# Reordered sums, an earlier first product and more GpSimd adds in the last block of a quantized feed-forward layer

### What is the reference?

```
h   = relu(concat([x, mean_over_rows(x), cond, cond]) @ W.T + b)       # x: 4 x 1024 x 512
q1  = quant_uint8(h);  w1q = quant_int8(w1)                            # one scale for h, one per row of w1
h2  = relu(q1 @ w1q.T + quant(b1))                                     # 2048 wide
q2  = quant_uint8(h2); w2q = quant_int8(w2)
out = x + q2 @ w2q.T + quant(b2)                                       # 512 wide
```

### Which lines change?

Four things. (1) Sum 3 of the first half for block 7 is made in block 7 after bias "5a" and no longer in block 6; sum 3 of the second half follows bias "5b" and no longer "5a". (2) The first product of a folded block waits for "m11a" of the folded block before, the last reader of its bank, and no longer for "m11b". (3) GpSimd's four row adds of block 6 wait for the sums (4, first half), (2, second), (4, second) and (3, second) of block 7; so far the first waited for all four of the first half and the others for all eight. (4) In block 7 GpSimd adds the piece "m11b" too, as its fifth; VectorE adds two pieces instead of three.

```diff
+        POOL_PIECES = [("m12a", 0, slice(0, D)), ("m12b", 1, LAST), ("m22a", 2, LAST), ("m22b", 3, LAST),
+                       ("m11b", 1, FIRST)]
-        LAST_PIECES = [("m11b", 1, FIRST), ("m21a", 2, FIRST), ("m21b", 3, FIRST)]
-        LAST_TAKES = ("m12a", "m12b", "m22a", "m22b")
+        LAST_PIECES = [("m21a", 2, FIRST), ("m21b", 3, FIRST)]
+        def sums_to(n, i, h):
+            order = (((1, 0), (2, 0), (4, 0), (1, 1), (2, 1), (4, 1), (3, 0), (3, 1)) if n - 1 in FOLDED else
+                     ((1, 0), (2, 0), (4, 0), (3, 0), (1, 1), (2, 1), (4, 1), (3, 1)))
+            return 8 * FOLDED.index(n) + order.index((i, h)) + 1
...
-            for n in (NB - 2, NB - 1):
-                for j in ROWS[n]:
-                    sp.wait_ge(summed, rows_to(n, j))
-                    store_part(n, j, LAST if n == NB - 1 and j > 0 else slice(0, D))
+            for j in ROWS[NB - 2]:
+                sp.wait_ge(summed, rows_to(NB - 2, j))
+                store_part(NB - 2, j, slice(0, D))
+            for i, (_, j, cols) in enumerate(POOL_PIECES):
+                sp.wait_ge(summed, rows_to(NB - 1) + i + 1)
+                store_part(NB - 1, j, cols)
             for i, (_, j, cols) in enumerate(LAST_PIECES):
                 sp.wait_ge(last_added, i + 1)
                 store_part(NB - 1, j, cols)
...
-                        if r == 3 and n + 2 in FOLDED and n + 1 in FOLDED:
-                            pool.wait_ge(hs_ready, 8 * FOLDED.index(n + 2) + 4)
-                        elif n + 1 in FOLDED:
-                            pool.wait_ge(hs_ready, 8 * FOLDED.index(n + 1) + (4 if r == 0 else 8))
+                        if n + 1 in FOLDED:
+                            pool.wait_ge(hs_ready, sums_to(n + 1, *((4, 0), (2, 1), (4, 1), (3, 1))[r]))
...
+            n = NB - 1
+            pool.wait_ge(xres_landed[n % 2], 16 * (n // 2 + 1))
+            for name, j, cols in POOL_PIECES:
+                at = n % SLOTS * WC + j * D
+                xs = x_res[:, at + cols.start:at + cols.stop]
+                pool.wait_ge(fold_taken, takes_to(n, name))
+                pool.tensor_tensor(xs, xs, OUT_ROWS[n % 2][:, j, cols], ALU.add).then_inc(summed, 1)
...
-                    pe.wait_ge(fold_taken, takes_to(FOLDED[FOLDED.index(n) - 1], "m11b"))
+                    pe.wait_ge(fold_taken, takes_to(FOLDED[FOLDED.index(n) - 1], "m11a"))
...
-                pe.wait_ge(hs_ready, sums + 5)
+                pe.wait_ge(hs_ready, sums_to(n, 1, 1))
...
-                pe.wait_ge(hs_ready, sums + 6)
+                pe.wait_ge(hs_ready, sums_to(n, 2, 1))
...
-                pe.wait_ge(hs_ready, sums + 7)
+                pe.wait_ge(hs_ready, sums_to(n, 4, 1))
...
-                pe.wait_ge(hs_ready, sums + 8)
+                pe.wait_ge(hs_ready, sums_to(n, 3, 1))
...
-                if n == NB - 1 and row > 0 and cols == FIRST:
+                if n == NB - 1 and (row, cols) in [(j, c) for _, j, c in LAST_PIECES]:
...
                 bias(n, "5a", F5[0], b2_over)
                 if not plain:
+                    sum_of(n, 3, 0)
+                bias(n, "5b", F5[1], b2_over)
+                if not plain:
                     sum_of(n, 3, 1)
-                bias(n, "5b", F5[1], b2_over)
...
                 result(n, "c22b", "7b", 3, LAST, F1[1], FV[1], "k5b")
-                if more:
-                    sum_of(n + 1, 3, 0)
                 result(n, "c11b", "2b", 1, FIRST, F2[1], F2[1], "k1b")
```

More of the change, by code:

```diff
@@ L515, in _ @@
             sp.wait_ge(stored[0], 16 * (SLOTS - 1 + TJ))
-            sp.wait_ge(stored[1], 16 * (SLOTS - 1 + TJ + len(LAST_PIECES)))
+            sp.wait_ge(stored[1], 16 * (SLOTS - 1 + len(POOL_PIECES) + len(LAST_PIECES)))
         @block.gpsimd
@@ L603, in _ @@
                 fill(hid_words[1], i, hid_filled)
-            for n in BY_POOL:
+            for n in BY_POOL[:-1]:
                 pool.wait_ge(xres_landed[n % 2], 16 * (n // 2 + 1))
@@ L875, in folded @@
                 hs = HS[n % 2]
-                sums = 8 * FOLDED.index(n)
                 def part2(i, a, b, to, start=False):
@@ L1419, in sum_of @@
                 t1, t2, t3, t4 = (a[:, at, :] for a in HS[n % 2])
-                count = 8 * FOLDED.index(n) + 4 * h
                 if i == 1:
@@ L1426, in sum_of @@
                 elif i == 2:
-                    dve.wait_ge(hs_ready, count + 1)
+                    dve.wait_ge(hs_ready, sums_to(n, 1, h))
                     dve.tensor_tensor(t2, a11, t1, ALU.subtract).then_inc(hs_ready, 1)
                 elif i == 4:
-                    dve.wait_ge(hs_ready, count + 2)
+                    dve.wait_ge(hs_ready, sums_to(n, 2, h))
                     dve.tensor_tensor(t4, a12, t2, ALU.subtract).then_inc(hs_ready, 1)
```

### Where does the old version spend its time?

The page is one execution under the profiler, slowest core; times in us unless marked ns, Lnnn a source line. Parts: engine busy times, 40 slices in busy tenths (PEclk is TensorE's granted clock), DMA queues, the critical chain, the costliest instruction groups (busy, mean ns, idle before and its releaser), DMA issues.

```text
span 318.1 us, 4844 instructions
## 1 busy us (share of the span) xinstructions
PE 310.0 (97%) x1667; PEld 196.9 (62%) x1667; DVE 272.5 (86%) x605; ACT 207.8 (65%) x380; POOL 118.5 (37%) x100
## 2 busy tenths in 40 slices
PE   6999999999999999999999999999999999999994
PEld 6878888888776544444444444444458548647784
DVE  1689888997986699999999999989999597598976
ACT  2535875597386996366666655089959959986820
POOL 1067426624541499993090000450601400600135
PEclk9999999999999999999999999999999999999998
DMA  6999999999983369896992043060899996995815
GB/s 222 203 245 229 222 224 235 241 246 369 277 198 66 70 264 44 307 414 259 412 420 97 1 142 124 2 242 23 336 353 416 408 412 181 409 409 195 319 62 204
DMA packets 51960, 75.57 MB, mean 238 GB/s; under 512 B 20424, under 2 KB 35552, under 8 KB 47200
## 3 DMA queue, kind: packets, MB, share of 16 engines
q1 hardware_dynamic: 51744, 74.99, 78.5%
q10 hardware_dynamic: 192, 0.28, 0.4%
HBM read 45.89 MB, written 25.17 MB: 223 GB/s over the span
## 4 chain that ended last, share of the span: by engine, by line
PE 90%; DVE 6%; issue 2%; DMA 1%; ACT 1%; DVEq 0%
PE bank L643 28%; PE bank L768 21%; PE bank L870 17%; PE bank L881 12%; PE bank L740 7%; DVE hidden L1270 2%; PE bank L755 2%; DMA x_in<-in_x_dram 1%; PE bank L638 1%; DVE bank L1447 1%; PE bank L634 1%; PE bank L750 1%; PE bank L707 1%; DVE bank L1457 0%; DVE steps L1463 0%
## 5 line engine op out<-in xcount | busy, mean ns | idle before, releaser
L1270 DVE TENSOR_SCALAR_CACHE_REDUCE hidden<-bank,qb,hmax 128x512 f32<-128x512 f32 x62 | 47.4, 810 | 6.2 <-PE bank L768 3.8
L535 POOL TENSOR_TENSOR x_lo<-hidden,x_hi 128x512 fp32r<-128x512 f32 x28 | 35.4, 1292 | 46.0 <-ACT x_hi L961 46.0
L624 POOL TENSOR_TENSOR pool_r<-pool_r,steps 128x512 f32<-128x512 f32 x16 | 20.1, 1273 | 77.9 <-DVE steps L1463 38.1
L643 PE MATMUL bank<-x_hi,cw_hi 128*128 128x512 f32 x128 | 48.4, 394 | 0.2 <-ACT x_hi L961 0.2
L643 PE MATMUL bank<-x_lo,cw_hi 128*128 128x512 f32 x128 | 48.4, 390 | 0.0
L643 PE MATMUL bank<-x_hi,cw_lo 128*128 128x512 f32 x128 | 48.4, 389 | 0.0
L1290 DVE CUSTOM_DVE_ANT_0 hidden<-hidden,bank,hmax 128x512 f32<-128x512 f32 x66 | 45.9, 743 | 0.2
L1093 ACT ACTIVATE w_t<-hidden,s_quant 128x512 uint8<-128x512 f32 x56 | 36.4, 720 | 11.7 <-PE bank L870 11.7
L870 PE MATMUL bank<-w_t 128*128 128x512 f16 x192 | 41.9, 379 | 0.0
L1093 ACT ACTIVATE pool_q<-hidden,s_quant 128x512 uint8<-128x512 f32 x63 | 39.1, 711 | 0.2
L768 PE MATMUL bank<-pool_r,pool_q 128*128 128x512 f16 x144 | 36.3, 379 | 0.0
(11 more groups left out here) (170 smaller groups left out, 542.1 us busy)
## 6 DMA issues: line engine op xcount, KB each, us to landing
hidden_spill<-hidden SPq DMA_DIRECT2D x16, 1024.0 KB, 10.4
hidden<-hidden_spill SPq DMA_DIRECT2D x16, 1024.0 KB, 12.0
x_in<-in_x_dram SPq DMA_DIRECT2D x32, 256.0 KB, 7.0
pool_r<-in_x_dram SPq DMA_DIRECT2D x8, 1024.0 KB, 6.2
pool_q<-in_L_ffn_w_dram SPq DMA_DIRECT2D x7, 1024.0 KB, 10.2
out_dram<-pool_r SPq DMA_DIRECT2D x6, 1024.0 KB, 10.0
pool_r<-in_L_cond_W_dram SPq DMA_DIRECT2D x2, 1024.0 KB, 9.9
out_dram<-pool_r SPq DMA_DIRECT2D x5, 256.0 KB, 2.0
```

The costliest lines, as they stand in the source:

```text
L535: pool.tensor_tensor(x_lo[:, n % 2, k, :], x_t[:, k, :], x_hi[:, n % 2, k, :].bitcast(F32), ALU.subtract).then_inc(lo_ready, 1)
L624: pool.tensor_tensor(xs, xs, OUT_ROWS[n % 2][:, j, :], ALU.add).then_inc(summed, 1)
L643: return pe.matmul(REL[ot][:, :], w[:, k, ot * P:(ot + 1) * P], v[:, n % 2, k, :], start=(k == 0 and w is cw_hi and v is x_hi), stop=(k == ...
L1270: dve.tensor_scalar(hidden[:, at:at + TB], y_bank[:, :], qb1[:, ft:ft + 1], hmax[:, ft:ft + 1], ALU.add, ALU.max, accum_out=hmax[:, ft:ft ...
```

### How fast was the old version?

| what | before |
|---|---|
| median of 3 runs (lowest, highest) | 320.47 us (319.92 to 322.45) |
| the profiled execution, its own time | 319.93 us |
| its span | 318.1 us |
| TensorE busy | 310.0 us, 97% |
| VectorE busy | 272.5 us, 86% |
| ScalarE busy | 207.8 us, 65% |
| GpSimd busy | 118.5 us, 37% |
| chain that ended last, share by engine | PE 90%, DVE 6%, issue 2%, DMA 1%, ACT 1% |

### Faster or slower?

New time over old: 0.9951, so close to no change.

The changed kernel took 318.43 us (median of 9 runs) beside 319.92 us for the kernel before on the same chip (9 runs): a ratio of 0.9951, 95% interval 0.9936 to 0.9966, so about 1.6 us less by the ratio and 1.5 by the medians; the ratio leaves out one slow run of the changed kernel (323.92 us). The forecast was 319.5 us with a range from 318.6: the direction was right, the gain was larger than forecast, and the median lies just under the range. Part of the distance is the base: the sum started from 320.47 us, the median of three runs, and nine runs gave 319.92.

A forecast was written before the change was run, and what follows sets the result against it. The prediction took TensorE's nearly unbroken work in blocks 6 and 7, then VectorE's last add, to set the end. Closing the 0.73 us gap and shortening VectorE's tail gave 320.47 - 0.95, about 319.5 us, range 318.6 to 320.6.

The forecast's parts named there:

- The gap between the blocks: TensorE between blocks 6 and 7: waiting for "m11a" instead of "m11b" closes the 0.73 us of idle time.
- the bracket's 0.73 us: TensorE's idle time between blocks 6 and 7, 0.73 us, which the prediction took off its end at 314.12.
- VectorE's tail: End of block 7: with the "m11b" add on GpSimd, last product to last add takes about 1.0 us, before 1.24.
- The last store follows as before: End of kernel: last add about 0.95 us sooner, at 314.4, with the last store following it as before.
- GpSimd must keep up: GpSimd's rows of block 6 end near 309, its fifth piece near 313.4, ahead of VectorE's last add.
- The rival, that the row adds hold out VectorE's sums: Block 7: overlaps cost over 2 us beyond the slack, about 321.6 us; slower by over 1% given 0.03.
- VectorE's idle time ahead of the result of product 3a: Block 7: with product 3a ending near 308.2, about 0.55 us of the 1.28 us idle time stays as slack.

### Why was the prediction too cautious?

The prediction added up two terms, 0.73 us for TensorE's gap between blocks 6 and 7 and some 0.24 us for one add fewer on VectorE, about 0.95 us in all. The kernel became about 1.6 us faster (318.43 us beside 319.92, ratio 0.9951, interval 0.9936 to 0.9966). Measured in one profile of each kernel, from a common point near the end of block 6 (the start of a group of 16 matmuls), the end came 1.65 us sooner: 0.84 us from the gap, 0.33 us from VectorE's shorter tail, 0.48 us from the stores.

**The gap between the blocks: right, the size 0.11 us short.** The prediction said that the first product of block 7 waits for a scaling whose bank it doesn't use, and that the gap would close. It closed, and was worth 0.84 us: the bracket's 0.73 us leaves out what the modelled end of the matmul ahead overlaps, so the distance from start to start is the one to take. The prediction gave the closing of the gap to the changed wait alone and used the moved sum only to keep the later waits short. With only the wait put back in the changed kernel, 0.24 us of the gap came back; the other 0.60 us stayed closed, as the 0.68 us sum was out of VectorE's way to that scaling. The split depends on the order: for the wait alone, which was not run, the kernel before gives an estimate of some 0.5 us, as the second product would then wait some 0.3 us for the scaling that frees its own bank. By that estimate neither alone closes the gap.

**VectorE's tail: right.** The prediction said that with one add given to GpSimd VectorE would end sooner after TensorE. Predicted 1.0 us from the last product's end to the last add's end, measured 0.92 us (312.82 to 313.74), before 1.24 us. With the fifth piece given back to VectorE the last add ended 0.31 us later.

**"The last store follows as before": wrong, and this is the step that failed.** The prediction put the change in the store's delay at nothing. SyncE issues the stores in one fixed order, some 0.45 us each when they follow one another. In the kernel before, GpSimd's last piece was ready at 314.44, and three pieces of VectorE stood behind it, so the last store went out 0.45 us after VectorE's last add (315.81 after 315.36). With GpSimd done earlier (312.83) it goes out 0.03 us after that add (313.77 after 313.74). In the kernel before with those three stores moved to ScalarE's queue and nothing else, the last store went out 0.04 us after the same last add, and the end came 0.49 us sooner after it.

**The main cause of the outcome is GpSimd's earlier row adds, which the prediction treated only as a condition ("GpSimd must keep up").** With the sum and the wait changed and GpSimd left as before, TensorE and VectorE were 0.85 us sooner, but the kernel took 319.99 us beside 320.03: the last store was issued 1.42 us after VectorE's last add. With the whole change but late row adds, it took 320.16 us, and its span ended some 2.0 us later than the changed kernel's. With the whole change but the fifth piece, the last store was issued 0.03 us after VectorE's last add, and the kernel took 318.58 us beside 320.12; from there to the kernel with the sum and the wait alone, only the start of the row adds changes, and the end comes some 1.5 us later. The start of the rows decides whether what TensorE and VectorE gain reaches the end. The early rows alone were not run; with the fifth piece but without the sum and the wait the kernel took 319.13 us beside 320.03. The kernel before stood just at the point where both sides end together, VectorE's last add at 315.36 and GpSimd's last piece, with four stores to issue, at 314.44, and so a gain of TensorE and VectorE alone gives nothing, a gain of GpSimd alone only what the queue of stores held back (0.45 us), and both together more than the chain of waits shows.

**The rival, that the row adds hold out VectorE's sums: real, but small, as forecast.** Two sums took 0.97 and 0.91 us in place of 0.69 and 0.68. Together 0.51 us, where some 0.2 us each was expected, and VectorE's idle time ahead of the result of product 3a fell to 0.21 us, where 0.55 us was expected. With late row adds, and the sum and the wait changed, that idle time was 0.67 us and the sums took 0.69 and 0.68 us, so the overlaps used up 0.46 us of it and still held no product up. With a row add that starts before the sum, the sum waits for most of the rest of it: the row add that starts at 302.75 ends at 304.02, the sum begins at 303.59 and ends at 304.56. The additions with one operand in PSUM kept their 0.42 us. The Trainium skill, "SBUF — State Buffer", section "Who interferes with whom", says that a VectorE instruction with two SBUF inputs contends with a GpSimd instruction that reads SBUF, and that the port pair they share is an exclusive lock. If the row add holds that lock to its end, the sum would end at 304.02 + 0.69 = 304.71, an estimate; the trace agrees within 0.15 us (304.56).

**The time itself.** The forecast of 319.5 us stood on 320.47 us, a median of three runs; nine runs gave 319.92. That 0.55 us and the missing 0.5 us of the stores, in about equal parts, are the distance to 318.43 us. A range that began at 318.6 had room for one of them. The forecast had the gap and the tail too small as well, by some 0.2 us together; against that, the medians show a gain of 1.49 us where the two profiles show 1.65.

What stays open: the profiled executions differ by up to 1.4 us ahead of that common point, where no code was changed; these experiments don't tell what makes them differ.

### What carries over to other kernels?

At the end of a kernel, follow the last stores and not only the last computation: list when each one was ready and when it was issued, and look at which engine's piece stands ahead in the queue. Where two engines end within a microsecond of each other, shortening one can give nothing; here the changed sum and wait alone gave 0.04 us, GpSimd's early rows and fifth piece alone 0.9 us, and all together 1.5 us. When a gap shows a wait on the wrong event, look also at what delays that event: moving work out of its way closed 0.60 us of the gap by itself, and waiting for the right event the last 0.24 us.

### What did the runs show of the hardware?

Issuing the last store, of 128 KB, took SyncE 0.33 to 0.39 us where the queue was empty ahead of it (0.39 in the kernel after), and 0.45 us where it directly followed others (0.45 in the kernel before, whose last four took 1.79 us together). The end came 2.2 to 2.3 us after the last issue began in every kernel (before 2.29, after 2.23, with the sum and the wait alone 2.26, with late row adds 2.34). ScalarE's queue served as well: with the kernel before otherwise unchanged, its three stores took 1.94 us from the first issue to the end of the last, paced by VectorE's adds. A GpSimd add of 512 columns took 1.27 us, and 1.68 us where it began 0.13 us after an f16 sum of VectorE: with the sum and the wait changed and the row adds waiting as before, it started at 302.81 beside a sum from 302.68 to 303.37 that kept its 0.69 us. In the changed kernel the row add started first, kept its 1.27 us, and the sum took 0.97 us. In these overlaps the one that started second is the one that was stretched.
